# First quarter of Wq loaded in two transfers, low parts in halves, and a new order of the tail of an adaLN attention block

## The diff under test

The first quarter of Wq comes in two transfers, one for each contraction chunk, and each of the two products of query step 0 waits for its own. GpSimd's low parts of Wq and Wout are computed in two halves each. The application of the second batch's norm goes from GpSimd to VectorE. The two broadcast rows of the second batch are fetched ahead of two loads of Wout. `x1` has three buffers for the tiles and `mlp` one more for the last store. The last tile's gate logits are computed with the expert product (264 columns) and no longer by a product of their own; the last expert and shared products wait for their second operand chunk only at their second part. The shared product of tile 1 moves from between steps 14 and 13 to behind the last output projection. The calls of all four computing engines are put in a new order throughout; below stand the starts and the ends of these lists.

```diff
-        ox, h2, x1 = sb("ox", [P, D]), sb("h2", [P, D]), sb("x1", [P, 2, D])
+        ox, h2, x1 = sb("ox", [P, D]), sb("h2", [P, D]), sb("x1", [P, LAST, D])
...
-        mlp = sb("mlp", [P, 2, D])
+        mlp = sb("mlp", [P, 3, D])
...
+            def load_first_wq(c):
+                sp.dma_start(wq_raw(0)[:, c, :], wq_v[0, :, c, :]).then_inc((wq_half, wq_got[0])[c], 16)
...
-            load_wq(0)
+            load_first_wq(0)
+            load_first_wq(1)
...
+            sp.wait_ge(rows_stored, 16)
+            sp.dma_start(rows1[:, :, :], late_dram[1, 0:2, :].partition_broadcast(P)).then_inc(rows_in, 16)
             load_wo(2)
             load_wo(3)
             sp.dma_start(gout[:, :], g_out.partition_broadcast(P // 4)).then_inc(gout_in, 16)
-            sp.wait_ge(rows_stored, 16)
-            sp.dma_start(rows1[:, :, :], late_dram[1, 0:2, :].partition_broadcast(P)).then_inc(rows_in, 16)
...
             def q_first(i):
-                pe.wait_ge(wq_got[i], 16)
+                if i > 0:
+                    pe.wait_ge(wq_got[i], 16)
...
                 for c in range(DC):
+                    if i == 0:
+                        pe.wait_ge((wq_half, wq_got[0])[c], 16)
                     last = pe.matmul(ps_q[:, :], xn_f[:, 0, c, :], wq_raw(i)[:, c, :], start=(c == 0), stop=(c == DC - 1))
...
             def expert(t):
                 if t == LAST:
                     pe.wait_ge(ht_done, t + 1)
-                    pe.wait_ge(ht1_done, 1)
...
-                width = D if t == LAST else EG
...
+                    if t == LAST and c == DC - 1:
+                        pe.wait_ge(ht1_done, 1)
+                    last = pe.matmul(eg_bank(t), ht[:, c, :], experts[:, c, :], start=(c == 0), stop=(c == DC - 1))
...
             # TensorE, end of the list
             scores(15, 1)
             scores(15, 0)
+            out_project(13)
             sums(14)
             attend(14)
-            shared(1)
-            out_project(13)
             sums_last()
             attend(15)
             out_project(14)
             out_plain(15)
+            shared(1)
             h_transpose(2)
+            expert(2)
             up(2)
-            expert(2)
+            h_transpose(3)
             shared(2)
-            h_transpose(3)
-            last_logits()
+            expert(3)
             up(3)
-            expert(3)
             shared(3)
...
             # ScalarE, start of the list
             begin()
             xf_take(0)
+            wkv_high()
             wq_high(0)
-            wkv_high()
             q_squares(0)
+            wq_high(1)
             xf_take(1)
-            rows_copy()
             q_root(0)
             k_squares_first(0)
-            wq_high(1)
...
             # VectorE, start of the list
             first_stats(0)
+            first_apply(0)
             first_stats(1)
-            first_apply(0)
             first_scale(0)
             first_shift(0)
+            first_apply(1)
             first_mean(0)
-            first_apply(1)
+            second_stats(0)
+            xf_take(0)
             first_scale(1)
-            xf_take(0)
             first_shift(1)
-            second_stats(0)
             first_mean(1)
...
             # VectorE, end of the list
             o_norm(15)
-            tail_stats2(2)
+            gate_top(1)
+            gate_weight(1)
             tail_h(2)
             tail_stats1(3)
             tail_center(3)
             tail_residual(3)
             tail_stats2(3)
             tail_h(3)
+            combine(1)
+            last_h_take()
             gate_top(2)
-            last_h_take()
             gate_weight(2)
             gate_top(3)
             combine(2)
...
             # GpSimd
+                for c in range(DC):
+                    last = sub(wq_l[:, c, cols], wq_raw(g)[:, c, :], wq_h[:, c, cols].bitcast(F32))
```

More of the change, by code:

```diff
@@ L580, in shared @@
                     pe.wait_ge(wdn_scaled, 1)
+                    pe.wait_ge(mlp_done, t)
                 down = wdn_gb if t >= KT else wdn
                 for c in range(DC):
+                    if t == LAST and c == DC - 1:
+                        pe.wait_ge(rt1_done, 1)
                     last = pe.matmul(shared_bank(t), rt[:, c, :], down[:, c, :], start=(c == 0), stop=(c == DC - 1))
@@ L642, in _ @@
             q_transpose(7)
-            q_project(8)
+            out_plain(3)
             sums(5)
-            kv_second()
             attend(5)
+            q_project(9)
             scores(7, 0)
+            q_transpose(8)
             scores(7, 1)
-            out_project(4)
-            q_project(9)
             k_turn_second()
-            q_transpose(8)
             sums(6)
             attend(6)
+            q_project(10)
+            out_project(4)
+            scores(8, 0)
+            late_turn()
+            scores(8, 1)
+            q_transpose(9)
             out_project(5)
-            q_project(10)
-            late_turn()
-            scores(8, 0)
             sums(7)
-            q_transpose(9)
-            scores(8, 1)
+            q_project(11)
             attend(7)
-            q_project(11)
+            h_transpose(0)
             scores(9, 1)
@@ L669, in _ @@
             q_project(12)
+            q_transpose(11)
             attend(8)
-            out_project(7)
[L672 to L677, removed]
+            scores(10, 0)
+            scores(10, 1)
+            up(0)
+            sums(9)
+            q_project(13)
+            out_project(7)
+            expert(0)
             attend(9)
-            q_project(13)
-            expert(0)
             scores(11, 0)
+            q_transpose(12)
             scores(11, 1)
-            q_transpose(12)
-            out_project(8)
             shared(0)
             sums(10)
+            attend(10)
             q_project(14)
             q_transpose(13)
-            attend(10)
             scores(12, 1)
+            scores(12, 0)
+            out_project(8)
             sums(11)
-            scores(12, 0)
             out_project(9)
+            q_project(15)
             attend(11)
-            q_project(15)
-            h_transpose(1)
-            q_transpose(14)
             scores(13, 0)
             scores(13, 1)
+            q_transpose(14)
+            out_project(10)
             sums(12)
+            out_project(11)
             attend(12)
-            out_project(10)
-            out_project(11)
+            h_transpose(1)
             scores(14, 0)
             scores(14, 1)
+            q_transpose(15)
+            up(1)
+            attend(13)
             sums(13)
-            attend(13)
-            up(1)
-            q_transpose(15)
+            expert(1)
             out_project(12)
-            expert(1)
             scores(15, 1)
             scores(15, 0)
+            out_project(13)
             sums(14)
             attend(14)
-            shared(1)
-            out_project(13)
             sums_last()
@@ L936, in _ @@
             q_hi(2)
+            sum_hi(1)
+            q_squares(3)
+            q_root(3)
             sum_exp(0)
-            wq_high(3)
-            q_squares(3)
-            sum_hi(1)
             exps0(2)
-            q_root(3)
+            late_copy()
+            sum_ln(1)
             exps1(2)
[L944 to L947, removed]
             q_squares(4)
             q_hi(3)
+            q_root(4)
+            sum_exp(1)
             sum_hi(2)
-            q_root(4)
+            exps0(3)
@@ L952, in _ @@
+            wq_high(3)
+            q_squares(5)
+            exps1(3)
+            q_hi(4)
+            q_root(5)
+            sum_ln(2)
+            sum_hi(3)
+            sum_exp(2)
+            wo_high(0)
+            exps0(4)
+            q_squares(6)
+            q_hi(5)
+            sum_ln(3)
+            exps1(4)
+            q_root(6)
+            sum_hi(4)
             wo_high(1)
             wo_high(2)
[L954 to L966, removed]
+            xn_hi(0)
             sum_exp(3)
-            sum_hi(4)
-            xn_hi(0)
             xn_hi(1)
-            q_root(6)
+            q_squares(7)
             exps0(5)
+            q_root(7)
+            sum_ln(4)
+            exps1(5)
+            sum_exp(4)
             q_hi(6)
-            exps1(5)
@@ L975, in _ @@
-            q_squares(7)
-            sum_ln(4)
-            sum_exp(4)
+            o_hi(4)
+            k_squares_second()
             sum_hi(5)
[L979 to L982, removed]
+            k_root_second()
+            q_squares(8)
             exps0(6)
             q_hi(7)
+            q_root(8)
+            exps1(6)
+            v_hi_second()
             sum_ln(5)
             sum_exp(5)
-            q_squares(8)
-            k_squares_second()
@@ L989, in _ @@
             sum_hi(6)
-            q_root(8)
-            k_root_second()
+            q_squares(9)
+            o_hi(5)
             exps0(7)
-            o_hi(5)
-            v_hi_second()
+            q_root(9)
```

(201 more changed lines are left out.)

138 lines of the change are left out of this document (65 added, 73 removed).

## The program it belongs to

```python
mod = (silu(c) @ wmod).reshape(16, 6, 1, 256)        # sa, ca, ga, sb, cb, gb; |ga|, |gb| at least 0.25
h = layernorm(x) * (1 + ca) + sa                     # x: (16, 256, 256)
xn = layernorm(h) * g_norm
q, k, v = xn @ Wq, *split(xn @ Wkv)                  # 16 query heads of 128, one key and value head
q, k = l2norm(q * 16) * 4, l2norm(k) * 4
out = softmax(q @ k.T) @ v                           # per head, 256 x 256
x = x + ga * layernorm(out @ Wout) * g_out
h = layernorm(x) * (1 + cb) + sb
shared = relu(h @ W_up.T) @ W_down.T
rw = softmax(top_k(h @ W_gate.T, 2))
x = x + gb * (shared + sum(rw) * (h @ W_expert))
```

## Where the time went without the edit

| what | value |
|---|---|
| measured time, median of 3 runs | 149.51 us (149.01 to 149.78) |
| profiled execution, its own time | 148.17 us |
| its span (slowest core; all cores 145.1 to 146.4) | 146.4 us |
| TensorE (PE) busy | 138.1 us, 94% |
| VectorE (DVE) busy | 113.2 us, 77% |
| ScalarE (ACT) busy | 108.7 us, 74% |
| GpSimd (POOL) busy | 58.9 us, 40% |
| granted TensorE clock of the cores | 0.997 to 1.000 |
| chain that ended last | PE 66%, DVE 11%, DMA 8% |

### Its profile

The page is one execution under the profiler, slowest core; times in us unless marked ns, Lnnn a source line. Parts: engine busy times, 40 slices in busy tenths (PEclk is TensorE's granted clock), DMA queues, the critical chain, the costliest instruction groups (busy, mean ns, idle before and its releaser), DMA issues.

```text
span 146.4 us, 2490 instructions; the slowest of 8 cores (145.1 to 146.4 us)
## 1 busy us (share of the span) xinstructions
PE 138.1 (94%) x730; PEld 111.4 (76%) x730; DVE 113.2 (77%) x252; ACT 108.7 (74%) x246; POOL 58.9 (40%) x61
## 2 busy tenths in 40 slices
PE   7898969999999999999999999999999999999782
PEld 7775545666886867888888889888888979888661
DVE  0477578789789969989998879768997597477672
ACT  3007999999969978899769986977887986860430
POOL 0133995966508603099404420403128245004410
PEclk9999999999999999999999999999999999999999
DMA  4748069965740000410000000000001000000102
GB/s 87 206 140 270 15 172 249 311 206 156 131 158 0 4 0 2 103 40 2 4 2 0 0 0 2 4 0 0 0 2 40 1 0 0 0 7 0 36 0 72
DMA packets 7329, 8.86 MB, mean 61 GB/s; under 512 B 1002, under 2 KB 5524, under 8 KB 7316
## 3 DMA queue, kind: packets, MB, share of 16 engines
q1 hardware_dynamic: 6884, 8.64, 20.7%
q10 hardware_dynamic: 432, 0.07, 0.3%
HBM read 8.17 MB, written 0.53 MB: 59 GB/s over the span
## 4 chain that ended last, share of the span: by engine, by line
PE 66%; DVE 11%; DMA 8%; issue 4%; ACT 4%; POOL 3%; SPq 1%; DVEq 0%; POOLq 0%
DMA rows<-late_rows 5%; PE ps_o L474 4%; PE ps_q L395 4%; DMA wmod_sb<-wmod 4%; PE ps_sim L436 4%; PE ps_out L503 4%; PE ps_out L504 4%; PE ps_out L508 4%; PE ps_sim L439 4%; PE ps_o L475 3%; PE ps_o L478 3%; PE ps_sim L437 3%; PE ps_t L417 3%; PE ps_q L295 3%; PE ps_q L296 3%
## 5 line engine op out<-in xcount | busy, mean ns | idle before, releaser
L1564 POOL TENSOR_TENSOR p_l<-pr,p_h 128x512 fp32r<-128x512 f32 x15 | 19.4, 1291 | 40.5 <-ACT p_h L849 40.5
L436 PE MATMUL ps_sim<-q_h,k_h 128*128 128x512 f32 x32 | 14.4, 449 | 1.1 <-DVE k_l L1093 1.1
L1093 DVE TENSOR_TENSOR p_l<-ps_sim,p_h 128x512 fp32r<-128x512 f32 x16 | 11.0, 687 | 3.2 <-ACT ps_sim L841 3.1
L1623 POOL TENSOR_TENSOR ers<-ew,mhalf 128x1 f32<-128x1 f32 x8 | 4.4, 554 | 21.3 <-DVE ew L1285 21.3
L439 PE MATMUL ps_sim<-q_l,k_h 128*128 128x512 f32 x32 | 12.8, 399 | 0.0
L1240 DVE TENSOR_TENSOR qn<-ps_q,rq 128x512 f32<-128x512 f32 x16 | 11.0, 686 | 2.2 <-ACT rq L828 2.2
L437 PE MATMUL ps_sim<-q_h,k_l 128*128 128x512 f32 x32 | 12.6, 393 | 0.0
L474 PE MATMUL ps_o<-p_h,v_h 128*128 128x512 f32 x30 | 12.4, 414 | 0.1
L1093 DVE TENSOR_TENSOR q_l<-ps_t,q_h 128x512 fp32r<-128x512 f32 x16 | 10.9, 682 | 2.1 <-ACT q_h L735 1.9
L1263 DVE TENSOR_TENSOR ps_s<-ps_sim,pr 128x512 f32<-128x512 f32 x15 | 10.4, 693 | 2.5 <-ACT rden L859 2.2
L1235 DVE TENSOR_REDUCE qsum<-sq 128x4 f32<-128x512 f32 x16 | 10.9, 680 | 1.9 <-ACT sq L818 1.8
(11 more groups left out here) (240 smaller groups left out, 400.2 us busy)
## 6 DMA issues: line engine op xcount, KB each, us to landing
w_in<-wq SPq DMA_DIRECT2D x4, 512.0 KB, 6.7
w_in<-wo SPq DMA_DIRECT2D x4, 512.0 KB, 5.3
wmod_sb<-wmod SPq DMA_DIRECT2D x1, 1024.0 KB, 10.6
wmod_sb<-wmod SPq DMA_DIRECT2D x2, 256.0 KB, 5.6
out_gates<-late_rows SPq DMA_DIRECT2D x2, 256.0 KB, 4.8
out<-mlp SPq DMA_DIRECT2D x3, 128.0 KB, 1.7
xin<-x SPq DMA_DIRECT2D x2, 128.0 KB, 4.1
wkv_in<-wkv SPq DMA_DIRECT2D x1, 256.0 KB, 5.8
```

Source lines behind the costliest of these rows:

```text
L436: pe.matmul(ps_sim[c][:, :], k_h[:, b, key], q_h[:, :], start=True, stop=False)
L1093: return dve.tensor_tensor(o, a, b, ALU.subtract)
L1564: return pool.tensor_tensor(o, a, b, ALU.subtract)
```

## On the chip

The edit cost 2.6% of the run time.

The changed kernel took 153.83 us (median of 4 runs, 152.42 to 155.45) against 149.37 us of the kernel before (median of 4, 149.01 to 149.78): 1.0255 times as long, 95% interval 1.0155 to 1.0356. It is slower; whether by 2% or more, the interval leaves open. The ratios in this document compare undisturbed runs alone, so that a ratio need not be the quotient of the two medians.

What follows compares the result with a forecast made beforehand. The prediction took TensorE to be practically without idle time from about 25 to 135 us, leaving mainly the beginning and end. Terms of 0 (beginning), 0.3 (middle) and 0.3 us (end) off 149.51 gave 148.9 us, range 147.8 to 150.2.

Steps and rivals of the forecast that it cites:

- The reordering from 25 to 135 us can give back only small gaps: Middle: TensorE has practically no idle time, so reordering can return only the small gaps between 40 and 60 us.
- The rows no longer wait behind two loads of Wout, worth 0.3 us: Middle: the second batch's two broadcast rows avoid waiting behind two Wout loads; the gaps that go are worth 0.3 us.
- The start is 0 net, within half a us: Beginning: an earlier first query product and a held-back second one were counted as 0 net, within half a us.
- up to 1.05 us had been set down: Beginning: ScalarE's rounding of Wq's second quarter before the second tile's copy holds the second query product back up to 1.05 us.
- the way to a slower time: Beginning: ScalarE waits for Wq's second quarter, 1 us lost with TensorE idle, the end gives nothing: 150.4 us.
- The gain set against it: Beginning: halving Wq's first quarter and scaling the first tile earlier start the first query product 0.2 to 0.4 us earlier.
- 0.3 us for the end: End: net gain of 0.3 us from moving tile 1's shared product, after the parts that go back.
- 0.86 us moved, less 0.2 and 0.35: End: shared product moved, 0.86 us; tighter run-up to last products costs 0.2, tile 1's combination on the last chain 0.35.
- the 0.6: Whole kernel: beginning 0, middle 0.3 and end 0.3 sum to 0.6 us off 149.51.
- The chances: Whole kernel: 0.42 faster by over 0.5%, 0.40 within 0.5%, 0.18 slower by over 0.5%.

## Review

### Why the prediction was wrong

The prediction was 148.9 us, 147.8 to 150.2, with 0.18 for slower. Measured were 153.83 us and a ratio of 1.0255 (1.0155 to 1.0356).

**The main cause, which the prediction did not have at all.** VectorE's four operations that apply the second batch's rows now run at the same time as GpSimd's low part of the last quarter of Wq. Either engine's operation then waits for the other's: a pair that took 0.88 us takes up to 2.94 us, VectorE comes up to 3 us late to the next query norm, and TensorE stands idle for 2.9 us on the three cores of the profiled execution where three of the four operations are caught, for 1.1 us where two are, and for nothing where one is. Three comparisons show it. With GpSimd made to wait until the rows are applied, and nothing else changed, the kernel took 150.87 us (ratio 1.0101, 1.0031 to 1.0172) and the pairs 0.88 us again: by the ratios 2.3 of the 3.8 us lost came back. In a kernel in which ScalarE's order at the start was put back too, the same added wait took the time from 154.19 us (ratio 1.029, 1.0195 to 1.0386) to 149.89 us (ratio 1.0044, 1.0010 to 1.0079). With the one VectorE call that prepares the rows put back to its old place, so that they arrive some 5 us earlier and only one operation is caught, it took 149.89 us (ratio 1.0023, 0.9985 to 1.0060). It takes both halves of the new order to make the harm: the low part on GpSimd, some 11 to 15 us later because ScalarE's rounding of that quarter was moved back, and the rows, fetched later because VectorE's call was.

The Trainium skill, SBUF — State Buffer, section "Who interferes with whom", says that a VectorE instruction with two inputs in SBUF contends with a GpSimd instruction that reads SBUF, and that "Issue order, not op shape, decides who blocks". The trace agrees: the rows' operations read two SBUF tensors (0.88 us for two alone, up to 2.94 us beside GpSimd), and GpSimd's two halves, which took 2.50 us alone, took 2.99 us on core 3 of the changed kernel, where VectorE's first had begun before them (41.01 against 41.07 us).

**"The reordering from 25 to 135 us can give back only small gaps": the step that failed.** From TensorE being busy without a gap from 60 to 70 us it was concluded that a new order of the middle could only win. That a full engine has no gaps says nothing of what a new order makes the others do. The operations that feed it were moved by several microseconds against each other, on three engines, and were not placed beside each other before the sum was made. From 45 to 50 us TensorE went from 5.00 us busy to 2.09 us on the slowest core. The stretch was put down as 0.3 us won; on the three cores with the 2.9 us wait it took 116.8 to 117.4 us and not 114.2 to 115.0 us.

**"The rows no longer wait behind two loads of Wout, worth 0.3 us".** The transfer was moved ahead, but the VectorE call that releases it was moved back by more: the store was issued at 33.8 to 37.9 us and not at 27.1 to 28.1 us, and the fetch at 35.5 to 39.5 us and not at 32.9 to 34.0 us. The full change holds both moves, and the forecast took in only the first. The rows landed at 43.2 us on the slowest core where they had landed at 40.8 us.

**"The start is 0 net, within half a us".** That the second quarter's rounding would hold TensorE was right, the size was not. Where the second quarter of Wq had landed (cores 1 and 3 of the changed kernel), its rounding ahead of the second tile's copy cost little: from the first query product to the first scores it took 8.74 us and not 8.47 us, where up to 1.05 us had been set down. Where it had not landed, ScalarE stood still up to 2.2 us for it and TensorE up to 2.5 us, and the same stretch took 12.57 us on core 6. First scores came at 20.1 to 24.2 us, before at 19.2 to 20.3 us. That ScalarE might wait for the transfer was named as the way to a slower time, at 1 us. The gain set against it did not come: the first query product began at 11.1 to 12.4 us, before at 10.7 to 11.8 us. How much of the total the start costs by itself is open: with ScalarE's order put back alone nothing was gained (154.19 us), since all cores then met the wait in the middle, and a copy that frees a bank was delayed by the same edit; together with GpSimd held back it was 149.89 us against 150.87 us with GpSimd held back alone, whose intervals overlap. The kernel with only the rows' call put back has the start exactly as changed and was level with the kernel before (0.9985 to 1.0060), so that in its ten runs the start cannot have cost much over 1 us.

**The clock** was in no term. A core whose TensorE had stood idle for 2.5 to 2.9 us was in some cases granted 0.50 of the full clock for 3 to 4 us soon afterwards, and lost another 1 to 2 us. The slowest of eight cores sets the time, so that one such core is enough.

**The end, and what the middle was to give.** The forecast was 0.3 us for gaps in the middle and 0.3 us for the end (0.86 us moved, less 0.2 and 0.35). The marks of the trace do not part the gaps from the moved product: on cores whose middle had no long wait, first scores to last statistics took about 114.0 us against 114.7 us, 0.7 us less where 0.3 + 0.86 - 0.2, so 0.96 us, had been forecast, and most of it can be the gaps, since a core of the kernel before that had none took 114.2 us. The last chain grew from 8.53 to 8.98 us, 0.45 us and not 0.35. Net 0.25 us of the 0.6. Even without the two new waits the forecast gain would not have come in full, and the moved shared product gave less than its 0.86 us; why is open.

**The chances.** Slower had 0.18. The cores of the kernel before ran the middle within 0.8 us of each other (114.2 to 115.0 us); this change moved waits on transfers into the path, and the cores came out 4.8 us apart between the best and the slowest, and the metric takes the worst. A best core at 145.8 us was no help.

### What to carry to other kernels

When the order of several engines is changed at once, lay the new neighbours beside each other before adding up gains: above all every VectorE operation that reads two SBUF tensors against what GpSimd does in the same microseconds, since each can hold the other for a whole operation (here 0.88 us for a pair became up to 2.94 us). Where they have to meet, shorter operations on GpSimd limit the harm for a single caught operation (1.91 us for the pair against 3.01 us). Follow a moved transfer back to the call that releases it, on whichever engine that is; here the transfer went ahead of two loads and its releaser back by more than 5 us. On eight cores, think twice before putting an operation behind a transfer whose landing differs from core to core (12.4 to 16.4 us here), if something on the path stands behind it in the same engine's order: the slowest core sets the time.

### What was not expected of the hardware

- VectorE and GpSimd took turns, operation by operation: four operations of 0.44 us against three of about 1.4 us took 4.7 us in all (43.23 to 47.91 us), and two against one of 2.4 and one of 1.3 us took 4.02 us. With GpSimd's operation in two halves VectorE got its turn in between, so that one caught operation made a pair last 1.91 us and not 3.01 us; where three were caught nothing was won.
- TensorE's granted clock fell to the lower level, 0.50, after an idle stretch of 2.5 us (core 6 at the start), of 2.9 us (three of four cores with ScalarE's order put back) and once of 2.3 us (with GpSimd's low parts whole), but not on all: in the changed kernel's own profile cores 0, 1 and 4 stood idle for 2.9 us and kept 1.00 in the windows behind it.
- Making one engine wait longer (GpSimd idle for 3.17 us on core 0 and not 1.15 us) made the kernel 2 to 3 us faster.
